# Squares of two LayerNorm units from TensorE to ScalarE and VectorE, and x of chunk 0 sent for behind LoRA's last part

## The chip, the cores and the metric

One Trainium2 chip, all 8 cores. Each core computes 1024 of the 8192 tokens (batch b, half h of its 2048) and writes them alone; nothing passes between cores inside the launch. The metric is the device time of the slowest core in microseconds, the median of the runs. For each program there is also one profiled execution, with its own time and the trace of every core; rows are those of the slowest core (core 7) where nothing else is said.

## The reference

One layer on x of shape (4, 2048, 4096), float32:

```python
def _layernorm(x, axis=-1, eps=1e-5):
    m = jnp.mean(x, axis=axis, keepdims=True)
    v = jnp.var(x, axis=axis, keepdims=True)
    return (x - m) / jnp.sqrt(v + eps)
...
q = q.reshape(b, s, 32, 128).transpose(0, 2, 1, 3).reshape(b, 8, 4, s, 128).transpose(0, 2, 1, 3, 4)   # q = x @ wq
scores = jnp.einsum('bghqd,bhdk->bhqk', q, k) / jnp.sqrt(128)     # sums over the 4 query heads g of a group
values = jnp.einsum('bhqk,bhkd->bhqd', softmax(scores), v)        # k = x @ wk, v = x @ wv: 8 heads
...
x = x + values @ wo                          # of layernorm(x)
x = x + base_out + delta                     # of layernorm(x): x @ kernel + bias, LoRA chosen by gate, shared LoRA
```

Since the scores are summed over the four query heads of a group ahead of the softmax, the kernel adds up wq's four parts and works with 8 heads of Q. LayerNorm's mean is taken off x, which is kept as bf16; the factor 1/sqrt(var + eps) is applied to the rows of K, Q and V when they leave PSUM.

## The kernel before, in words

The program is written engine by engine (run_sync, run_gpsimd, run_vector, run_scalar, run_tensor), each a fixed order of instructions with semaphores between them. No planner sets an order: it is written out by hand. What stands behind a wait in one engine's list waits too.

**Phase one: LayerNorm units and K, V jobs.** x of the batch is cut in 8 units of 256 tokens (units 0 to 3 are the other core's half, 4 to 7 the own half), laid out features by tokens. Each unit has four groups of 128 x 2048 float32 (8 feature blocks of 256 tokens), 1 MB each, loaded by SP (line 307) into stgA, stgB or stgC; units 4 to 7 all go through stgA. For a unit u: VectorE adds up the features (unit_sum, lines 596 to 612: a tree 1024, 512, 256 wide), TensorE's mean(u) makes the mean by a product with a matrix of 1/4096 (line 912), VectorE takes it off and writes bf16 xc (unit_centre, line 566, v_c counts the groups), TensorE's gram(u) multiplies each 128-token block with itself over 32 feature blocks, 64 matmuls of 128x128 (line 925, t_g), VectorE keeps the diagonal by a product with the identity (unit_diag, line 573, v_d), TensorE's variance(u) sums it over the partitions (lines 930 to 932, t_v), ScalarE takes the root (unit_sd, lines 814 and 815, a_sd) and VectorE the reciprocal (unit_rstd, line 581, v_r). Between these stand the jobs of K and V: kq (line 962) and vv (line 976), each 32 matmuls into one of six PSUM banks in turn, copied out by VectorE (kq_copy) or ScalarE (v_copy, line 824). The order in which TensorE meets them is the list at the end of run_tensor's first part: after mean(4), jobs 10 to 13, gram(4), 14, 15, variance(4), then the V jobs from 16 on with mean(5) behind job 22, gram(5) behind 26, variance(5) behind 28, mean(6) behind 34. SP loads group g of unit u > 3 when the group that was in its place has been centred (line 302).

**Weights.** POOL issues the weight slices, float32 cast to bf16, into a ring of five places (slice_in, line 384, two halves each; a slice waits until the jobs of the one before it in its place are done), parts of wq that VectorE adds up (part_in, line 392, two places; QADD_AT sets at which step VectorE adds) and parts of wo that VectorE sums (wo_sum_in, line 408, WSUM_AT). POOL's order is written out by hand too. Later POOL loads wo itself, 8 tiles (lines 508 and 511: four when job Q(7, 0) is done, four when the last job is).

**Attention.** 64 steps t, of which each makes scores, max, Exp, the transposes and the product with V for one 128-token block of one head (VectorE: line 723 and 728). Between them stand, by tables, the own K, Q and V jobs (FILL), VectorE's additions (line 757 for q parts, 737 for wo's sum) and, from step 25 on, one LoRA step k = t - 25 of 32 (LORA_AT, lines 766 and 769): it adds one part of A or B, weighed by the gate, to lacc. SP loads the parts, two places in turn (line 322): part k waits until step k - 2 is done (v_l). Step 31 is followed by the cast and by mB.

**The Wo product.** From step 58 the first items of the list WO go between the attention's steps: the mean of the product, then 32 feature tiles for chunk 0 (512 tokens) and 32 for chunk 1 (line 1083). VectorE adds x of the chunk (line 707) from eight tiles xt0, filled by x0_in (line 293): the first eight are sent for in SP's LoRA loop behind part 28, each later one when its place is free. Then come the second LayerNorm (squares on ScalarE, line 852, summed by POOL, line 526) and, from about 1017 us, 64 products with the kernel matrix (line 1177), which TensorE runs one behind the other until the end.

Of the kernel before, what the change touches and what calls it, by code (L numbers as in the profile page):

```python
# [9 lines left out]
AF = mybir.ActivationFunctionType  # L10
# [131 lines left out]
def build_nc():  # L142
# [111 lines left out]
    with contextlib.ExitStack() as stx:  # L254
# [32 lines left out]
        p_q2 = mk("p_q2")  # L287
        a_z, v_z = mk("a_z"), mk("v_z")

        def run_sync(e):
            def x0_in(m):
                e.dma_start(out=xt0[m % 8][:, :], in_=xres[0, m // 4][:, (m % 4) * 512:(m % 4 + 1) * 512]).then_inc(d_x0[m % 8], 16)

            e.dma_start(out=idn[:, :], in_=ident).then_inc(d_id, 16)
            for u in range(8):
                for g in range(4):

                    if u == 3:
                        e.wait_ge(v_c, g + 1)  # L300
                    elif u > 3:
                        e.wait_ge(v_c, 4 * (u - 1) + g + 1)
                    if u in (1, 2) and g == 0:

                        e.wait_ge(d_w[0 if u == 1 else 3][0], 16)
                    sem = (d_xb if u == 1 else d_xb2 if u == 2 else d_x)[g]
                    e.dma_start(out=STG[u][g][:, :], in_=xln[u][:, g * 2048:(g + 1) * 2048]).then_inc(sem, 16)
                if u == 0:
                    e.dma_start(out=gate_s, in_=gate_i).then_inc(d_small, 16)
                    e.dma_start(out=bias_s, in_=bias_i).then_inc(d_small, 16)  # L310
            for k in range(32):
                b = k % 2
                if k < 2:
                    e.wait_ge(v_ws, 17)
                else:
                    e.wait_ge(v_l, k - 1)
                if k == 18:
                    e.wait_ge(v_lo, 1)
                    e.dma_start(out=s_la, in_=lbf[:, :]).then_inc(d_lo[0], 16)
                if k == 22:  # L320
                    e.wait_ge(d_lo[0], 16)
                e.dma_start(out=lst[b][:, :], in_=(lat, lbt)[k // 16][k % 16]).then_inc(d_lst[b], 16)
                if k == 28:

                    e.wait_ge(t_job, JOB[("V", 3, 7, 1)] + 1)
                    e.wait_ge(v_qa, 42)
                    for m in range(8):
                        x0_in(m)
            e.wait_ge(v_lo, 2)
            e.dma_start(out=s_lb.rearrange("r (a c) -> (r a) c", a=4), in_=lbf[:, :]).then_inc(d_lo[1], 16)  # L330

            for n in range(32):
                e.wait_ge(v_xn, n + 1)
                e.dma_start(out=s_xnew[n], in_=xt0[n % 8][:, :]).then_inc(d_x0s[n % 8], 16)
                m = n + 5
                if 8 <= m < 32:
                    e.wait_ge(v_c2, m - 7)
                    e.wait_ge(d_x0s[m % 8], 16 * (m // 8))
                    x0_in(m)
                if n == 24:  # L340
                    e.wait_ge(t_o, 64)
                    for i in (0, 1):
                        e.dma_start(out=xt1[i][:, :], in_=xres[1, i]).then_inc(d_x1[i], 16)
                if n == 28:
                    for i in (2, 3):
                        e.dma_start(out=xt1[i][:, :], in_=xres[1, i]).then_inc(d_x1[i], 16)
            e.wait_ge(d_lo[1], 16)
            for i in (4, 5):
                e.dma_start(out=xt1[i][:, :], in_=xres[1, i]).then_inc(d_x1[i], 16)
            for i in range(8):  # L350
                e.wait_ge(d_x0s[i], 64)
            e.wait_ge(v_c2, 32)
            for i in (6, 7):
                e.dma_start(out=xt1[i][:, :], in_=xres[1, i]).then_inc(d_x1[i], 16)

            e.wait_ge(t_wo, 48)
            e.dma_start(out=A3[:, :, 0:32], in_=s_la.rearrange("p (kc r) -> p kc r", r=32)).then_inc(d_la, 16)
            e.dma_start(out=B_cat[0:32, :], in_=s_lb).then_inc(d_la, 16)
            e.wait_ge(t_wo, 64)
            e.wait_ge(t_v2, 2)  # L360
            for m in range(8):
                e.dma_start(out=xnb[m][:, :], in_=s_xnew[m]).then_inc(d_xn[m], 16)
            for o in range(32):
                e.wait_ge(v_y, 2 * o + 1)
                e.dma_start(out=out[0, o], in_=xnb[o % 8][:, :]).then_inc(d_out0[o % 8], 16)
                if 1 <= o < 25:
                    m = o + 7
                    e.wait_ge(d_out0[m % 8], 16 * (m // 8))
                    e.dma_start(out=xnb[m % 8][:, :], in_=s_xnew[m]).then_inc(d_xn[m % 8], 16)
                e.wait_ge(v_y, 2 * o + 2)  # L370
                e.dma_start(out=out[1, o], in_=x1(o)).then_inc(d_out1, 16)
            for i in range(8):
                e.wait_ge(d_out0[i], 64)
            e.wait_ge(d_out1, 512)

        def run_gpsimd(e):
# [68 lines left out]
            wo_sum_in(3)  # L446
            part_in(2, 4)
            slice_in(26)
            slice_in(27)
            wo_sum_in(4)  # L450
            part_in(2, 5)
            wo_sum_in(5)
            wo_sum_in(6)
            slice_in(29)
# [89 lines left out]
        def run_vector(e):  # L544
# [24 lines left out]

            def unit_diag(u):  # L570

                e.wait_ge(t_g, u + 1)
                e.tensor_tensor(accq.rearrange("p (a t) -> p a t", a=2), psO[:, 0:256].rearrange("p (a t) -> p a t", a=2),
                                idn[:, :].unsqueeze(1).to_broadcast([128, 2, 128]), ALU.mult).then_inc(v_d, 1)

            def unit_rstd(u):
                e.wait_ge(a_sd, u + 1)
# [80 lines left out]
            for n in (5, 6, 7):  # L658
                kq_copy(n)
            unit_centre(4)  # L660
            for n in range(8, 13):
                kq_copy(n)
            unit_diag(4)
            for n in range(13, 16):
                kq_copy(n)
            e.wait_ge(v_kq, 16)
# [1 line left out]
            unit_sum(5)  # L668
            unit_mean(5)
            unit_centre(5)  # L670
            unit_diag(5)
            unit_sum(6)
            unit_rstd(5)
            unit_mean(6)
# [131 lines left out]
        def run_scalar(e):  # L806
# [18 lines left out]
                             AF.Identity, scale=rC[:, rc:rc + 1]).then_inc(a_v, 1)  # L825

            e.wait_ge(v_one, 2)
            for u in range(5):
                unit_sd(u)
            n0 = JOB[("V", 0, 0, 0)]  # L830
            for n in range(n0, N_PH1):
                v_copy(n)
                if n - n0 == 14:
                    unit_sd(5)
            for n in (0, 1, 2, 3):
# [73 lines left out]
        def run_tensor(e):  # L909
# [17 lines left out]

            def variance(u):
                e.wait_ge(v_d, u + 1)
                e.matmul(psO[:, 0:256], onesf[:, :], accq[:, :], start=True, stop=True)  # L930
                e.matmul(psO[:, 256:257], accq[:, 0:128], onesf[:, 0:1], start=True, stop=True)
                e.matmul(psO[:, 257:258], accq[:, 128:256], onesf[:, 0:1], start=True, stop=True).then_inc(t_v, 1)
# [83 lines left out]
            mean(4)  # L1016
            for n in range(10, 14):
                kq(n)
            gram(4)
            for n in (14, 15):  # L1020
                kq(n)
            variance(4)
            for n in range(16, N_PH1):
                vv(n)
                if n == 22:
                    mean(5)
                if n == 26:
                    gram(5)
                if n == 28:
                    variance(5)  # L1030
                if n == 34:
# [264 lines left out]
```

## Time and profile before

| | us |
|---|---|
| median of 3 runs (lowest to highest) | 1495.0 (1494.67 to 1495.02) |
| profiled execution, its own time | 1493.93 |
| its span, slowest core (cores: 1481.9 to 1492.4) | 1492.4 |
| TensorE busy in the span | 1383.1 (93%) |
| VectorE, ScalarE, POOL busy | 731.5, 311.0, 209.6 |

The span is the time from the first to the last instruction of a core. A busy share says little by itself here: TensorE is the engine that is nearly always busy, so what counts is where it is not and what it does where it is. A row of a timeline has the start, the duration, the engine, the line of the kernel and what is written from what; in brackets stands how long the engine had been idle before and what ended that. In the waits a row reads who waited, for whom, how long in total, how often and the longest. In the rows on DMA issues the last number is the median time from issue to landing.

### The profile page before, as it was taken

How to read it: one execution, taken by the hardware profiler on the slowest of the kernel's cores; microseconds unless marked ns; L12 is line 12 of the kernel's file. 1: busy time of each engine (PE TensorE's matmuls, PEld its weight loads, DVE VectorE, ACT ScalarE, POOL GpSimd, SP SyncE). 2: the span in 40 equal slices, each digit the busy share in tenths (PEclk: the TensorE clock that was granted, in tenths of full speed). 3: DMA queues.
4: the chain of work that ended last, by engine and by line, in shares of the span. 5: the costliest groups of instructions: out<-in, count | busy, mean ns of one | idle time of the engine just before them, and what ended most of it. 6: DMA issues, size and time to landing. Idle time of an engine off the chain costs nothing.

```text
span 1492.4 us, 25006 instructions; the slowest of 8 cores (1481.9 to 1492.4 us)
## 1 busy us (share of the span) xinstructions
PE 1383.1 (93%) x9592; PEld 838.8 (56%) x9592; DVE 731.5 (49%) x772; ACT 311.0 (21%) x471; POOL 209.6 (14%) x286
## 2 busy tenths in 40 slices
PE   2789999999999999999999079999999999999998
PEld 1678589876676577576655045444444444444443
DVE  5686353233556787676774168696222112211221
ACT  0000011110444444444544046232000000000000
POOL 0001000110111111010000005686000000000000
PEclk9899999999999999999999589999999999999999
DMA  8949928892988997886948906868856666566521
GB/s 207 247 141 200 224 59 171 131 208 44 153 147 137 164 166 141 185 167 140 195 115 146 205 35 203 250 169 134 197 124 139 120 136 132 118 140 124 114 64 43
DMA packets 73664, 221.35 MB, mean 148 GB/s; under 512 B 15888, under 2 KB 15888, under 8 KB 67344
## 3 DMA queue, kind: packets, MB, share of 16 engines
q0 software_dynamic: 35264, 117.98, 48.4%
q1 hardware_dynamic: 38288, 101.78, 21.5%
q8 instruction: 82, 1.34, 0.4%
q14 instruction: 30, 0.25, 0.1%
HBM read 312.01 MB, written 25.69 MB: 226 GB/s over the span
## 4 chain that ended last, share of the span: by engine, by line
PE 79%; DMA 11%; DVE 3%; another core or an unknown queue 3%; issue 2%; ACT 1%; POOL 0%; SPq 0%; DVEq 0%; ACTq 0%; POOLq 0%
PE psS L1177 19%; PE psF L962 13%; PE psF L1177 10%; PE psF L976 6%; PE psS L976 4%; PE psS L962 4%; PE psF L1083 4%; PE psS L1115 4%; PE psS L1083 3%; DMA ring<-wk 3%; PE psO L1145 3%; DMA qt<-wq 2%; DMA ring<-wq 2%; DVE stats L723 2%
## 5 line engine op out<-in xcount | busy, mean ns | idle before, releaser
L962 PE MATMUL psF<-xc,ring 128*128 128x512 bf16 (+1 forms) x1184 | 262.5, 369 | 4.6 <-DMA ring<-wk 4.6
L962 PEld LDWEIGHTS psF<-xc,ring 128*128 128x128 bf16 x1184 | 113.2, 99 | 112.7 <-issue 5.7
L723 DVE TENSOR_REDUCE stats<-psS 128x1 f32<-128x2048 f32 x64 | 146.3, 2286 | 17.8 <-PE psS L1115 17.1
L1177 PE MATMUL psS<-xc,kbuf 128*128 128x512 bf16 x672 | 148.5, 379 | 0.0
L889 ACT ACTIVATE P_tm<-psS,stats 128x2048 bf16<-128x2048 f32 x64 | 125.9, 1967 | 87.1 <-DVE stats L723 84.8
L798 DVE TENSOR_TENSOR psS<-psS,rB 128x512 f32<-128x512 f32 x42 | 29.4, 699 | 233.5 <-PE psS L1180 233.5
L976 PE MATMUL psF<-ring,xc 128*128 128x256 bf16 x1184 | 138.7, 273 | 0.0
L976 PEld LDWEIGHTS psF<-ring,xc 128*128 128x128 bf16 x1184 | 114.6, 98 | 16.5
L1177 PEld LDWEIGHTS psS<-xc,kbuf 128*128 128x128 bf16 x672 | 65.7, 98 | 79.3
L962 PE MATMUL psS<-xc,ring 128*128 128x256 bf16 (+1 forms) x672 | 98.9, 309 | 6.3 <-DVE xc L566 6.3
L976 PE MATMUL psS<-ring,xc 128*128 128x256 bf16 x864 | 96.3, 273 | 0.0
L526 POOL TENSOR_TENSOR accq<-accq,sq 128x512 f32<-128x512 f32 x62 | 89.5, 1444 | 33.6 <-ACT sq L852 26.4
L1177 PE MATMUL psS<-xc_1b,kbuf 128*128 128x512 bf16 x420 | 94.1, 379 | 0.0
L976 PEld LDWEIGHTS psS<-ring,xc 128*128 128x128 bf16 x864 | 84.4, 98 | 9.9
L962 PEld LDWEIGHTS psS<-xc,ring 128*128 128x128 bf16 x672 | 68.0, 102 | 35.6 <-issue 8.7
L1145 PE MATMUL psO<-V_oth,PT 128*128 128x128 bf16 x512 | 40.2, 223 | 49.2 <-DVE PT L728 49.1
L515 POOL DMA_DIRECT2D kbuf<-ker x64 | 34.0, 534 | 358.0 <-PE psS L1180 229.8
L1177 PE MATMUL psF<-xc,kbuf 128*128 128x512 bf16 x352 | 77.8, 379 | 0.0
L798 DVE TENSOR_TENSOR psF<-psF,rB 128x512 f32<-128x512 f32 x22 | 15.4, 699 | 117.1 <-PE psF L1180 117.1
L1177 PEld LDWEIGHTS psS<-xc_1b,kbuf 128*128 128x128 bf16 x420 | 41.1, 98 | 49.5
L884 ACT ACTIVATE PT<-psT 128x1024 bf16<-128x1024 bf16 x64 | 65.6, 1024 | 14.9 <-PE psT L1128 14.9
L566 DVE TENSOR_TENSOR xc<-stgA,acc 128x2048 bf16<-128x2048 f32 x24 | 53.4, 2286 | 24.5 <-PE psF L976 24.0
(142 smaller groups left out, 1658.1 us busy)
## 6 DMA issues: line engine op xcount, KB each, us to landing
kbuf<-ker POOLq DMA_DIRECT2D x64, 512.0 KB, 7.7
stgA<-xln SPq DMA_DIRECT2D x24, 1024.0 KB, 15.2
qt<-wq POOLq DMA_DIRECT2D x42, 512.0 KB, 9.9
ring<-wk POOLq DMA_DIRECT2D x32, 512.0 KB, 11.5
ring<-wv POOLq DMA_DIRECT2D x32, 512.0 KB, 12.8
ring<-wq POOLq DMA_DIRECT2D x22, 512.0 KB, 12.0
wsb<-wo POOLq DMA_DIRECT2D x16, 512.0 KB, 10.9
lst<-lat SPq DMA_DIRECT2D x16, 512.0 KB, 7.5
```

What stands on the lines that cost most here:

```text
L526: ins = e.tensor_tensor(accq2[:, :], accq2[:, :], sq2[n % 2][:, :], ALU.add)
L566: e.tensor_tensor(xc[:, LN_SLOT[u], g * 8:(g + 1) * 8, :], STG[u][g].rearrange("p (kc t) -> p kc t", t=256), acc[:, :].unsqueeze(1).to_bro ...
L723: e.tensor_reduce(nmx[:, t % 2:t % 2 + 1], psS[:, :], AX.X, ALU.max, negate=True).then_inc(v_mx, 1)
L798: mine(e.tensor_tensor(src, src, rB[:, c * 512:(c + 1) * 512], ALU.mult))
L884: e.activation(PT[0][:, :], psTb[:, :], AF.Copy).then_inc(a_cp, 1)
L889: e.activation(P_tm[t % 2][:, :], psS[:, :], AF.Exp, bias=nmx[:, t % 2:t % 2 + 1], accum_out=sexp[:, t % 2:t % 2 + 1]).then_inc(a_e, 1)
L962: ins = e.matmul(dst, ring[w][:, kc * 128:(kc + 1) * 128], x, start=(kc == 0), stop=(kc == 31))
L976: ins = e.matmul(bank(BANK[n])[:, 0:256], xc[:, LN_SLOT[unit], kc, (t % 2) * 128:(t % 2 + 1) * 128], ring[SLOT[s]][:, (kc % 16) * 256:(kc ...
L1083: ins = e.matmul(dst, wo_sb[ft // 4][:, (ft % 4) * 1024 + kc * 128:(ft % 4) * 1024 + (kc + 1) * 128], O_fm[kc][:, c * 512:(c + 1) * 512], ...
L1115: ins = e.matmul(psS[:, n * 512:(n + 1) * 512], Q_own[h % 2][:, qt * 128:(qt + 1) * 128], k, start=True, stop=True)
L1145: ins = e.matmul(psO[:, 0:128], PT[blk // 8][:, (blk % 8) * 128:(blk % 8 + 1) * 128], V_blk(blk, h * 128, (h + 1) * 128), start=(blk == 0) ...
L1177: e.matmul(bank(Y_BANK[n]), kbuf[o % 5][:, kc * 128:(kc + 1) * 128], xc2(c, kc), start=(kc == 0), stop=False)
```

## The change

TensorE no longer computes gram(4) and gram(5). Instead ScalarE squares the centred bf16 values of units 4 and 5, one activation for each group of 2048 columns, and writes them as float32 into the places of stgA that held this unit's x. VectorE adds them up in place by a tree (1024, 512, 256) and over the groups into accq, four sums a unit in place of one product with the identity; variance then works on accq as before. For unit 4 the squares stand ahead of ScalarE's unit_sd(4), and VectorE's sums between its copies of K jobs 10, 11 and 12; for unit 5 the squares stand behind the V copies 7 to 10, and VectorE's sums behind unit_centre(5). SP's loads of units 5 and 6 wait for the sums (v_sx, for the last group v_d) where they waited for the centring (v_c). Units 6 and 7 keep their products.

SP sends for the first eight x tiles of chunk 0 behind LoRA's part 31 instead of part 28; only the last four of them wait for v_qa. On POOL's queue slice 27 goes behind wo's sum part 4 and wq's part (2, 5).

```diff
@@ run_sync
                     if u == 3:
                         e.wait_ge(v_c, g + 1)
+                    elif u in (5, 6):
+                        if g < 3:
+                            e.wait_ge(v_sx, 3 * (u - 5) + g + 1)
+                        else:
+                            e.wait_ge(v_d, u)
                     elif u > 3:
                         e.wait_ge(v_c, 4 * (u - 1) + g + 1)
@@ run_sync, LoRA's parts
                 e.dma_start(out=lst[b][:, :], in_=(lat, lbt)[k // 16][k % 16]).then_inc(d_lst[b], 16)
-                if k == 28:
-                    e.wait_ge(t_job, JOB[("V", 3, 7, 1)] + 1)
+            e.wait_ge(t_job, JOB[("V", 3, 7, 1)] + 1)
+            for m in range(8):
+                if m == 4:
                     e.wait_ge(v_qa, 42)
-                    for m in range(8):
-                        x0_in(m)
+                x0_in(m)
@@ run_gpsimd
             slice_in(26)
-            slice_in(27)
             wo_sum_in(4)
             part_in(2, 5)
+            slice_in(27)
             wo_sum_in(5)
@@ run_vector
             def unit_diag(u):
-                e.wait_ge(t_g, u + 1)
+                e.wait_ge(t_g, u + 1 if u < 4 else u - 1)
...
+            def unit_sq(u, g):
+                s = STG[u][g]
+                e.wait_ge(a_sx, 4 * (u - 4) + g + 1)
+                for w in (1024, 512):
+                    mine(e.tensor_tensor(s[:, 0:w], s[:, 0:w], s[:, w:2 * w], ALU.add))
+                    settle()
+                if g == 0:
+                    e.wait_ge(t_v, u)
+                    ins = e.tensor_tensor(accq[:, :], s[:, 0:256], s[:, 256:512], ALU.add)
+                else:
+                    mine(e.tensor_tensor(s[:, 0:256], s[:, 0:256], s[:, 256:512], ALU.add))
+                    settle()
+                    e.wait_ge(v_sx, 3 * (u - 4) + g)
+                    ins = e.tensor_tensor(accq[:, :], accq[:, :], s[:, 0:256], ALU.add)
+                ins.then_inc(v_sx if g < 3 else v_d, 1)
...
             unit_centre(4)
-            for n in range(8, 13):
+            for n in (8, 9, 10):
                 kq_copy(n)
-            unit_diag(4)
+            unit_sq(4, 0)
+            unit_sq(4, 1)
+            kq_copy(11)
+            unit_sq(4, 2)
+            unit_sq(4, 3)
+            kq_copy(12)
...
             unit_centre(5)
-            unit_diag(5)
+            for g in range(4):
+                unit_sq(5, g)
@@ run_scalar
-            for u in range(5):
+            def unit_square(u, g):
+                e.wait_ge(v_c, 4 * u + g + 1)
+                e.activation(STG[u][g].rearrange("p (kc t) -> p kc t", t=256), xc[:, LN_SLOT[u], g * 8:(g + 1) * 8, :],
+                             AF.Square).then_inc(a_sx, 1)
+            for u in range(4):
                 unit_sd(u)
+            for g in range(4):
+                unit_square(4, g)
+            unit_sd(4)
             n0 = JOB[("V", 0, 0, 0)]
             for n in range(n0, N_PH1):
                 v_copy(n)
+                if 7 <= n - n0 < 11:
+                    unit_square(5, n - n0 - 7)
                 if n - n0 == 14:
                     unit_sd(5)
@@ run_tensor
             def variance(u):
                 e.wait_ge(v_d, u + 1)
+                if u in (4, 5):
+                    e.wait_ge(a_sd, u)
...
             for n in range(10, 14):
                 kq(n)
-            gram(4)
             for n in (14, 15):
                 kq(n)
             variance(4)
...
-                if n == 26:
-                    gram(5)
                 if n == 28:
                     variance(5)
```

## Rows read from the trace of the kernel before

**Rows 1.** The page, the span in 40 slices of 37.3 us: TensorE and its granted clock

```profile
PE   2789999999999999999999079999999999999998
...
PEclk9899999999999999999999589999999999999999
```

**Rows 2.** Waits of TensorE, 140 to 372 us, then 790 to 880 us: total, times, longest

```profile
PE psF L962 <- DMA ring<-wk: 0.6, 1, 0.6
...
PE psO L1145 <- DVE PT L728: 43.5, 4, 38.5
```

**Rows 3.** The chain of waits in order of time: start us, us, what

```profile
229.08 3.57 PE psO L925 x64
...
462.74 20.71 DMA qt<-wq
...
812.65 41.27 another core or an unknown queue
```

**Rows 4.** VectorE in order of time: start us, us, what [idle before, releaser]

```profile
215.78 8.90 DVE L566 TENSOR_TENSOR xc<-stgA,acc 128x2048 bf16<-128x2048 f32 x4
...
483.55 1.22 DVE L757 TENSOR_TENSOR ring<-ring,qt 128x2048 bf16<-128x2048 bf16 x1 [5.31 <-DMA qt<-wq]
...
548.81 1.23 DVE L757 TENSOR_TENSOR ring<-ring,qt 128x2048 bf16<-128x2048 bf16 x1 [0.32 <-DMA qt<-wq]
...
854.08 1.28 DVE L769 SCALAR_TENSOR_TENSOR lacc<-lst,stats,lacc 128x1024 f32<-128x1024 f32 x1 [41.43 <-DMA lst<-lbt]
...
867.03 1.28 DVE L769 SCALAR_TENSOR_TENSOR lacc<-lst,stats,lacc 128x1024 f32<-128x1024 f32 x1
...
885.48 0.69 DVE L707 TENSOR_TENSOR xt<-xt,psF 128x512 f32<-128x512 f32 x1 [1.54 <-PE psF L1083]
```

**Rows 5.** SP's queue in order of time, 790 to 860 us

```profile
792.52 5.71 SPq L293 DMA_DIRECT2D xt<-xres  x8
798.32 57.45 SPq L322 DMA_DIRECT2D lst<-lbt  x3
```

**Rows 6.** DMA issues at 779, 786, 792.5, 797, 457.6, 458.7, 224.9: KB, us to landing

```profile
lst<-lbt SPq DMA_DIRECT2D x1, 512.0 KB, 3.3
...
lst<-lbt SPq DMA_DIRECT2D x1, 512.0 KB, 14.5
...
xt<-xres SPq DMA_DIRECT2D x1, 256.0 KB, 21.0
...
xt<-xres SPq DMA_DIRECT2D x2, 256.0 KB, 54.7
...
ring<-wk POOLq DMA_DIRECT2D x2, 512.0 KB, 11.3
...
ring<-wv POOLq DMA_DIRECT2D x2, 512.0 KB, 17.1
...
stgA<-xln SPq DMA_DIRECT2D x1, 1024.0 KB, 20.8
```

**Rows 7.** TensorE in order of time: mean(5), variance(5), mean(6)

```profile
214.15 0.60 PE L912 MATMUL psT<-acc,onesf 128*128 128x256 f32 x2
...
239.47 0.60 PE L930 MATMUL psO<-accq,onesf 128*128 128x256 f32 x2
...
261.23 0.60 PE L912 MATMUL psT<-acc,onesf 128*128 128x256 f32 x2
```

**Rows 8.** Groups of instructions by shape, 0 to 450 us

```profile
L599 DVE TENSOR_TENSOR sc<-sc,stgA 128x1024 f32<-128x1024 f32 x18 | 22.0, 1224 | 9.5 <-DMA stgA<-xln 8.0 <-DVE sc L599 0.3 <-DVE sc L596 0.2
L889 ACT ACTIVATE P_tm<-psS,stats 128x2048 bf16<-128x2048 f32 x10 | 19.7, 1968 | 1.0 <-DVE stats L723 1.0
...
L604 DVE TENSOR_TENSOR sc<-sc 128x512 f32<-128x512 f32 x5 | 3.5, 692 | 0.9 <-DVE sc L599 0.5
...
L608 DVE TENSOR_TENSOR acc<-sc 128x256 f32<-128x256 f32 x5 | 2.1, 425 | 0.9 <-DVE sc L604 0.9
```

**Rows 9.** 540 to 550 us: engines' busy time, PEclk, DMA share, GB/s

```profile
540.00:550.00 10.00, 10.00 (x108) 8.61 (x106) 8.06 (x8) 4.86 (x9) 1.58 (x3) 1.00 1.05 169
```

More of the change, by code:

```diff
@@ L288, in build_nc @@
         a_z, v_z = mk("a_z"), mk("v_z")
+        a_sx, v_sx = mk("a_sx"), mk("v_sx")
         def run_sync(e):
```

## Prediction, made before the changed kernel was run

 So two kinds of gain are possible: less TensorE work where it is busy without a break, and the hole. The waits of TensorE by stretch [rows 2] sort them: from 140 to 372 us it waited 0.6 us for a transfer and next to nothing else, so a matmul less there is time less; from 790 to 880 it waited 43.5 us in 4 pieces for VectorE's copy into PT. The chain of waits in order of time [rows 3] has 41.27 us at 812.65 without an owner. VectorE's timeline [rows 4] gives it one: the LoRA step at 854.08 sat 41.43 us until its part (lst) landed. SP's queue [rows 5] says why that part: from 792.52 the eight x tiles of chunk 0 were issued, and the late part is the first one behind them, at 798.32. The landings [rows 6] complete it. A part alone lands in 3.3 us; the part just ahead of the x tiles took 14.5, beside wo's loads from POOL's queue, and so came at about 806.6; the first x tile took 21.0 (813.5) and the last 54.7 (852.9). The late part is behind all eight, so it had to come last. It starts 41 us of idling on every engine.
>
> The sum is made against the profiled execution: 1493.9 us, its slowest core's span 1492.4 and 1.5 around it. The median of the three runs is 1495.0, 1.1 above; I carry the difference over unchanged.
>
> **The tile products.** Removed are gram(4) and gram(5), 64 matmuls of 128x128 each, 3.57 us on the chain [rows 3], in a stretch where TensorE never waits: 7.1 us. Added on its path is only variance's wait. For unit 4 that costs nothing: VectorE's sums stand between the copies of K jobs 10 to 12 and have over 10 us of TensorE's K work as cover; if that went, each us late would be one of TensorE. The copies of jobs 11 and 12 come up to 6 us later, but a bank is written again only six jobs on; the same covers ScalarE's V copies behind a square. VectorE's two products with the identity (0.4 us each) go as well.
>
> For unit 5 the cover is gone. mean(5) starts at 214.15 - 3.57 = 210.6, centring starts 1.6 us behind mean as now (215.78 against 214.15) and lasts 8.9 [rows 4, 7], until 221.1. Then four groups of sums: 1.22 + 0.69 + 0.42 us with 0.17 between dependent ones for the first, another 0.42 + 0.17 for the other three [rows 8]: 2.7 + 3 x 3.3 = 12.4 us. ScalarE's squares are not what ends this: one of 2048 columns takes about 2.0 us (the Exp of that size, 1968 ns [rows 8]) and the four follow the V copies, one every 3.5 us, from about 215.6, the last done by about 228.1, before VectorE comes to it. The sums end at 233.5; TensorE reaches variance(5) at 239.47 - 7.14 = 232.3 [rows 7] and waits some 1.4 us with the semaphore's time. Bounds: 0, and 4 if the squares take twice as long. The term is **-5.7**.
>
> SP's loads of units 5 and 6 now wait for the sums rather than the centring, and everything of SP's queue is behind them, x of unit 7 too. Unit 5's last group goes out at about 171, 15 us later than now. By the 20.8 us of unit 6's last group, the longest of that place [rows 6], it lands at 192, its adds (four of 0.7) end by 195 and the unit's by 203; mean(5) is due at 210.6: covered. Unit 6's last group goes out at 233.5 instead of 224.9, when it landed at 245.7. By the same 20.8 it lands at 254.3, its adds end at 258, and mean(6), due at 261.23 - 5.7 = 255.5 [rows 7], waits 2 to 3. But those 20.8 us were the pile of four groups and the V slices' halves, issued around 219; the halves now start 3.6 us earlier, the groups later, and the bytes are the same, so the pile is through at about 246 again and nothing waits. I take 0 and keep 3 for the range.
>
> **Slice 27 behind part (2,5) on POOL's queue.** The part was issued at 462.74 and took 20.7 us [rows 3, 6]; VectorE waited 5.31 us for it [rows 4]. Ahead of it were slice 26's halves (11.3 us) and slice 27's, issued 1 us behind (17.1 us) [rows 6]: two halves take 17.1 + 1 - 11.3 = 6.8 us. Without them the part lands at 483.4 - 6.8 = 476.6, before VectorE asks (483.55 - 5.31 = 478.2): 5.3 us. Slice 27 is issued some 5 us later, and its first job stands several steps of attention on: nothing (without that cover, up to 5); wo's next load keeps its place behind all three. But the transfers are then the next limit: at 548.81 VectorE already waited 0.32 us for a part, in a stretch where the engines of DMA are at 1.05 [rows 4, 9]. That part's place in the queue was set by transfers that hardly paused since 457; of the pauses I count about 2.5 us that can close. So VectorE waits there about 3 us more. Net **-2.3**, between 0 (no pause closes) and -5.3 (the queue keeps up).
>
> **LoRA's last parts and x of chunk 0.** SP's queue loses eight issues (5.7 us [rows 5]) ahead of parts 29 to 31; its waits for t_job and for v_qa are long fulfilled, and the next thing behind the tiles in its order, the store of LoRA's second sum, waits for step 31 anyway. Part 28 lands at 806.6 as now. Part 29 takes the place of the first x tile, 7.0 us behind it, plus 1 for twice the bytes (half of a part alone is at most 1.7): 814.6, against a VectorE that is ready at 812.65: 2.0 us of wait. Part 30 goes out when step 28 is done, lands 8 later, 822.6; a step is 6.5 us (854.08 to 867.03 is two [rows 4]), so VectorE asks at 821.1: 1.5. Part 31 the same: 1.5. In place of 41.4 stand 5.0: **-36.4**. Ends: 41.4 if every part lands as when alone, and 17 if each takes 14.5 behind the one before (waits of 8.5, 8 and 8).
>
> The x tiles are late next. They go out from about 816 and begin behind part 31, at 830.6; the first lands 7.0 later, 837.6. The first add of the Wo product stood at 885.48 [rows 4], so now at 849.1: 11 us to spare. The others follow faster as wo runs out: the whole pile was through at 853.9 before, and parts 30 and 31, inside it now, add at most 3.3 each: 860.5 for the eighth. Three Wo items go to a step, so the eighth add is over two steps (13 us) behind the first, 862. I count 0; all eight only at the end would be 11.4. The half clock behind the hole goes with it: 0 to 2 us more, counted as 0. The rest, from the first Wo add to the end, is TensorE's own row of matmuls and moves as it is.
>
> Sum: 5.7 + 2.3 + 36.4 = 44.4; 1493.9 gives 1449.5 and the median **1450.6**.
>
> **Rivals.** (a) The LoRA parts land almost as when alone, since a queue's turn is short: no wait at parts 29 to 31, 5 us more, 1445.6. Speaks for it: 3.3 us alone. Against: part 28 had no x tile ahead of it and took 14.5 [rows 6]. The Trainium skill's page DMA: Bandwidth & Descriptors (SWDGE vs HWDGE vs iDMA) has an engine change queue at packet boundaries, a packet preferably at most 4096 bytes, which would give SP's queue about half of the engines; the row for part 28 speaks against it here. Chance 0.12.
> (b) x of chunk 0 is the late one: all tiles land at the end of the pile, 860.5, the first Wo add waits 11.4, 1462. For it: the last x tile took 54.7 us. Against: the first took 21.0, so they do not come together. 0.13.
> (c) The change does not do what it says at this place: wo's loads, not the x tiles, hold the parts back. Three parts at 14.5 behind each other, 24.5 us of wait in place of 5: 1470. Against: eight x tiles landed in 39.4 us, 5.6 each. 0.07.
> (d) Phase one gives nothing: x of unit 6 or the sums of unit 5 hold TensorE back by what the products cost: 1456. 0.08.
> (e) Slower: the x tiles are sent for behind the last part, and were they still out when the rest is ready, each us past 849.1 is one of the end; from 893.5 on the kernel is slower than before (tiles at 900 give 1501). Against it: nothing else is queued from 860. 0.02.
>
> **Numbers.** My forecast has 0.56, with 1446 to 1455 as its own range; 0.02 is left for nothing at all happening. With (a), (b) and (d) inside, and the bounds of slice 27 and of unit 6, the range is 1442 to 1463; outside are (c), (e) and a full 41.4 with every other bound at its good end. A measurement tells 0.2% (3 us) from no change. Faster 0.96, within it 0.02, slower 0.02.
>
> **What would show it.** Right: no product of unit 4 or 5 on TensorE; a wait of 1 to 2 us at variance(5), and attention starting 5 to 6 us earlier; no wait of VectorE at 478 and a wait of some 3 near 540; at LoRA's steps 29 to 31 waits of 1 to 3 us each; the first x tile landed before the first Wo add; no half clock near 840. Wrong: a wait of over 8 us on any LoRA step; VectorE's Wo adds waiting for x; TensorE waiting at mean(6); a wait at 540 as long as the one that went.

## The result, and the profile after

The changed kernel takes 1448.8 us (median of 4 runs, 1447.7 to 1449.5), against 1495.0 for the kernel before beside it (4 runs): 0.9689 of it, interval 0.9672 to 0.9706, 46.2 us less. The prediction was 1450.6. The profiled execution took 1449.1; its slowest core, core 6, has a span of 1447.6, 44.8 less than that of core 7 (1492.4), from which [rows 3, 4] were read. In these runs one core of each neighbouring pair is some 6 to 11 us longer than the other, and which one changes from run to run; so single times of two kernels are compared here by the slowest core, and sums by ratios or by means over the eight cores of the profiled executions. Some executions are longer, with one die or both at a lower granted clock; the ratios leave them out, and of such a profile only cores of the other die are read.

The page's slices, TensorE and its granted clock, against [rows 1]:

```profile
PE   2789999999999999999999699999999999999998
...
PEclk9899999999999999999999899999999999999999
```

The slice at 0 is now a 6, and where the clock had a 5 and an 8 it has one 8. Finer stretches say more than the slices. TensorE's busy time, those of PEld, DVE, ACT and POOL, its granted clock, DMA share and GB/s:

```profile
800.00:810.00 10.00, 6.93 (x61) 4.08 (x58) 5.67 (x6) 4.17 (x6) 0.86 (x2) 1.00 1.03 195
810.00:820.00 10.00, 6.49 (x47) 4.57 (x48) 5.10 (x6) 5.39 (x8) 1.26 (x3) 0.66 1.00 201
820.00:830.00 10.00, 3.44 (x38) 2.50 (x36) 6.60 (x13) 3.62 (x5) 0.00 (x0) 0.79 1.02 175
830.00:840.00 10.00, 10.00 (x52) 4.86 (x51) 3.98 (x4) 3.12 (x4) 0.00 (x0) 0.87 1.00 189
```

The hole is gone, but TensorE is still idle for some 13 us between 800 and 830, and its clock is at the lower of its two levels (1.2 GHz) for a part of 810 to 840. TensorE's waits from 780 to 960 us (us in total, times, longest), against the 43.5 of [rows 2]:

```profile
PE psO L1185 <- DVE PT L759: 7.7, 5, 4.7
...
PE psO L1139 <- ACT On L910: 1.4, 2, 0.7
```

VectorE in order of time, against [rows 4]:

```profile
211.99 8.90 DVE L574 TENSOR_TENSOR xc<-stgA,acc 128x2048 bf16<-128x2048 f32 x4
220.80 2.02 DVE L589 TENSOR_TENSOR stgA<-stgA 128x1024 f32<-128x1024 f32 x2
...
232.52 0.43 DVE L598 TENSOR_TENSOR accq<-accq,stgA 128x256 f32<-128x256 f32 x1 [0.17 <-DVE stgA L595]
...
473.20 1.22 DVE L788 TENSOR_TENSOR ring<-ring,qt 128x2048 bf16<-128x2048 bf16 x1
...
516.25 1.22 DVE L788 TENSOR_TENSOR ring<-ring,qt 128x2048 bf16<-128x2048 bf16 x1 [3.10 <-DMA qt<-wq]
...
797.34 1.28 DVE L800 SCALAR_TENSOR_TENSOR lacc<-lst,stats,lacc 128x1024 f32<-128x1024 f32 x1 [2.58 <-DMA lst<-lbt]
...
805.81 1.28 DVE L800 SCALAR_TENSOR_TENSOR lacc<-lst,stats,lacc 128x1024 f32<-128x1024 f32 x1 [2.52 <-DMA lst<-lbt]
...
813.83 1.28 DVE L800 SCALAR_TENSOR_TENSOR lacc<-lst,stats,lacc 128x1024 f32<-128x1024 f32 x1 [1.35 <-DMA lst<-lbt]
...
821.41 1.28 DVE L800 SCALAR_TENSOR_TENSOR lacc<-lst,stats,lacc 128x1024 f32<-128x1024 f32 x1 [1.63 <-DMA lst<-lbt]
...
838.90 0.69 DVE L738 TENSOR_TENSOR xt<-xt,psF 128x512 f32<-128x512 f32 x1 [1.54 <-PE psF L1123]
...
847.72 0.69 DVE L738 TENSOR_TENSOR xt<-xt,psF 128x512 f32<-128x512 f32 x1 [1.21 <-DMA xt<-xres]
```

Read from the top: unit 5's centring, then its sums, 220.80 to 232.95. The wait of 5.31 us for a part of Wq is gone (473.20), and one of 3.10 stands at 516.25. The last four LoRA steps (28 to 31) wait 2.58, 2.52, 1.35 and 1.63. Before, step 29 waited the 41.43 us, steps 30 and 31 not at all, and step 28 already 3.02:

```profile
806.70 1.28 DVE L769 SCALAR_TENSOR_TENSOR lacc<-lst,stats,lacc 128x1024 f32<-128x1024 f32 x1 [3.02 <-DMA lst<-lbt]
```

The first Wo add stands at 838.90, 46.6 earlier, and the fourth waits 1.21 for its x tile. TensorE at unit 5's variance, where two matmuls stood without a wait at 239.47 [rows 7]:

```profile
233.19 0.67 PE L973 MATMUL psO<-accq,onesf 128*128 128x256 f32 x2 [0.93 <-DVE accq L598]
```

ScalarE, the last of unit 5's squares and the first of the second LayerNorm:

```profile
225.80 1.90 ACT L861 ACTIVATE stgA<-xc 128x2048 f32<-128x2048 bf16 x1
...
852.25 1.15 ACT L893 ACTIVATE sq<-xc 128x512 f32<-128x512 bf16 x2 [4.22 <-DMA s_lb<-lbf]
```

SP's queue, against [rows 5], and the landings of what was issued from 780 to 845 us (KB each, median us to landing), against [rows 6]:

```profile
782.96 24.54 SPq L330 DMA_DIRECT2D lst<-lbt  x4
807.59 6.47 SPq L295 DMA_DIRECT2D xt<-xres  x8
823.57 0.33 SPq L338 DMA_DIRECT2D s_lb<-lbf  x1
```

```profile
lst<-lbt SPq DMA_DIRECT2D x4, 512.0 KB, 14.6
xt<-xres SPq DMA_DIRECT2D x8, 256.0 KB, 38.8
...
s_lb<-lbf SPq DMA_DIRECT2D x1, 256.0 KB, 28.6
```

The parts are now ahead of the x tiles and land some 14.6 us after their issue. Part 28 took 14.2 with nothing of SP's ahead of it; the three behind it, of which each is issued while the one before is in flight, landed 8.5, 8.0 and 7.6 us apart. The x tiles take a median of 38.8 us, 41.3 before, and only the store is behind them. The last row is a thing that the prediction had passed over: the store of LoRA's second sum has the x tiles ahead of it now, takes 28.6 us, and ScalarE's first square waits 4.22 us for it (line 890; lbf and sq2 lie at the same address).

### The profile page after: what moved, and what is told of

It reads as the page before. It is cut to its first block, busy times and chain, and to the rows that moved or that the text cites. A ratio compares the mean times of both kernels' runs of the same rounds, so it can differ in the third digit from the quotient of the medians.

```text
span 1447.6 us, 24828 instructions; the slowest of 8 cores (1433.7 to 1447.6 us)
## 1 busy us (share of the span) xinstructions
PE 1374.5 (95%) x9464; PEld 831.5 (57%) x9464; DVE 752.2 (52%) x800; ACT 325.6 (22%) x479; POOL 210.0 (15%) x286
## 4 chain that ended last, share of the span: by engine, by line
PE 77%; DMA 15%; DVE 3%; issue 2%; ACT 1%; POOL 0%; SPq 0%; DVEq 0%; ACTq 0%; POOLq 0%
PE psS L1217 20%; PE psF L1005 13%; PE psF L1217 11%; PE psF L1019 7%; PE psS L1005 4%; PE psS L1019 4%; PE psS L1123 4%; DMA ring<-wk 4%; PE psF L1123 3%; PE psS L1155 3%; PE psO L1185 3%; DMA qt<-wq 2%; DMA ring<-wq 2%; DMA lst<-lbt 2%; DMA s_lb<-lbf 2%
## 5 line engine op out<-in xcount | busy, mean ns | idle before, releaser
L925 ACT ACTIVATE PT<-psT 128x1024 bf16<-128x1024 bf16 x64 | 65.6, 1024 | 14.4 <-PE psT L1168 14.4
L759 DVE COPY PT<-psT 128x1024 bf16<-128x1024 bf16 x64 | 44.0, 687 | 47.2 <-PE psT L1174 47.1
L574 DVE TENSOR_TENSOR xc<-stgA,acc 128x2048 bf16<-128x2048 f32 x24 | 53.4, 2286 | 24.5 <-PE psF L1019 24.0
## 6 DMA issues: line engine op xcount, KB each, us to landing
ring<-wk POOLq DMA_DIRECT2D x32, 512.0 KB, 11.9
```

The source lines that it names most:

```text
L574: e.tensor_tensor(xc[:, LN_SLOT[u], g * 8:(g + 1) * 8, :], STG[u][g].rearrange("p (kc t) -> p kc t", t=256), acc[:, :].unsqueeze(1).to_bro ...
L759: e.tensor_copy(PT[1][:, :], psTb[:, :]).then_inc(v_cp, 1)
L925: e.activation(PT[0][:, :], psTb[:, :], AF.Copy).then_inc(a_cp, 1)
```

## The experiments

Ratios are to the kernel before, timed beside each run on the same chip (medians there from 1492.6 to 1494.2), with their 95% intervals.

**The three parts of the change, each alone.** First the kernel before with x of chunk 0 alone moved behind part 31:

```diff
-                if k == 28:
-                    e.wait_ge(t_job, JOB[("V", 3, 7, 1)] + 1)
-                    e.wait_ge(v_qa, 42)
-                    for m in range(8):
-                        x0_in(m)
+            e.wait_ge(t_job, JOB[("V", 3, 7, 1)] + 1)
+            for m in range(8):
+                if m == 4:
+                    e.wait_ge(v_qa, 42)
+                x0_in(m)
```

> The kernel before with one part of the change: the eight x tiles of chunk 0 sent for behind LoRA's part 31. Theory (the place in SP's queue held the parts back): the wait of 41 us at LoRA's step 29 becomes waits of 1 to 3 us at steps 29 to 31, the first Wo add comes 36 to 39 us earlier, the time falls by 35 to 39 us, to about 1458. Rival (the transfers' bytes, wo's above all, hold them back, whatever the order): a wait of over 20 us stays, spread over the steps, and the time falls by less than 20.

Measured: 0.9762 (0.9747 to 0.9777), 35.5 us less. Its waits at steps 28 to 31, in VectorE's order of time:

```profile
806.05 1.28 DVE L769 SCALAR_TENSOR_TENSOR lacc<-lst,stats,lacc 128x1024 f32<-128x1024 f32 x1 [1.72 <-DMA lst<-lbt]
814.59 1.28 DVE L769 SCALAR_TENSOR_TENSOR lacc<-lst,stats,lacc 128x1024 f32<-128x1024 f32 x1 [2.58 <-DMA lst<-lbt]
822.59 1.28 DVE L769 SCALAR_TENSOR_TENSOR lacc<-lst,stats,lacc 128x1024 f32<-128x1024 f32 x1 [1.33 <-DMA lst<-lbt]
830.05 1.28 DVE L769 SCALAR_TENSOR_TENSOR lacc<-lst,stats,lacc 128x1024 f32<-128x1024 f32 x1 [1.51 <-DMA lst<-lbt]
```

The small waits stand there with the order on SP's queue alone, without the other two parts. Next the changed kernel with that order and slice 27's place put back, so that the squares alone remain:

```diff
-            wo_sum_in(4)
-            part_in(2, 5)
             slice_in(27)
+            wo_sum_in(4)
+            part_in(2, 5)
```

> The kernel before with one part of the change: the squares of units 4 and 5 on ScalarE, summed by VectorE, with SP's loads of units 5 and 6 waiting for the sums. Theory: TensorE loses two products of 3.57 us and waits 0.9 to 1.4 us at variance(5); attention starts 5.7 to 6.3 us earlier and all of it stays to the end: 1489. Rival (given back in attention, where the transfers are near their limit): attention starts earlier all the same, but the end moves by less than 3 us.

Measured: 0.9968 (0.9955 to 0.9980), 4.8 us less. VectorE's first addition of a part of Wq, where attention starts, is 6.1 us earlier than in the run above on the same chip (371.9 against 378.0, means over the cores). That is the theory, though the interval, 3.0 to 6.7 us, does not shut out the rival's bound of 3. And slice 27's move alone (the same lines in the kernel before, the other way about):

> The kernel before with one part of the change: slice 27 behind part (2,5) on POOL's queue. Theory (the wait at step 12 goes, most of the rest comes back a few steps later since the transfers hardly pause): VectorE's wait of 5.3 us near 480 goes, one of 2.5 to 3.5 us appears at one of steps 16 to 20, the end moves by 1.5 to 3 us: 1492 to 1493.5. Rival (the queue keeps up): no new wait over 1 us and the end moves by 5 us: 1490.

Measured: 0.9971 (0.9961 to 0.9980), 4.3 us less. The time lies nearer to the rival's 5 than to the theory's 1.5 to 3, but the rival's waits do not hold: on core 2 the old wait is gone and a new one of over 1 us has come, as the theory had it, in VectorE's order of time:

```profile
519.81 1.23 DVE L757 TENSOR_TENSOR ring<-ring,qt 128x2048 bf16<-128x2048 bf16 x1 [2.62 <-DMA qt<-wq]
...
544.17 1.23 DVE L757 TENSOR_TENSOR ring<-ring,qt 128x2048 bf16<-128x2048 bf16 x1 [0.16 <-DMA qt<-wq]
```

The product of the three ratios is 0.9703, that of the whole change 0.9689: within the intervals the parts add up.

**Is slice 27 worth as much in the changed kernel?** Its slowest core had seemed to say 1.8 to 2.2. The changed kernel with slice 27 back in its old place:

> The changed kernel with slice 27 back in its old place on POOL's queue, all else as changed. It settles what that move is worth: alone it read 4.3 us by its ratio (0.9971), in the changed kernel's own trace 1.8 to 2.2. If it is worth about 2 there, the time stands at 0.9689 + 0.0014 = 0.9703 of the kernel before; if it keeps the 4.3 that it had alone, at 0.9718. In the trace a wait of about 5 us for a part of Wq is back near step 14, and the one of 3.1 near 516 is gone.

Measured: 0.9721 (0.9706 to 0.9736), 0.0032 or 4.8 us over the changed kernel; the two intervals just touch. The old wait is back:

```profile
479.25 1.22 DVE L788 TENSOR_TENSOR ring<-ring,qt 128x2048 bf16<-128x2048 bf16 x1 [5.07 <-DMA qt<-wq]
```

And with it the clock: on core 0 of this kernel, whose wait is 5.84 us at 477.81, TensorE's busy time and granted clock (columns as above) are

```profile
475.00:485.00 10.00, 3.89 (x26) 2.33 (x26) 6.07 (x6) 2.43 (x3) 0.53 (x1) 0.83 1.06 173
485.00:495.00 10.00, 9.95 (x64) 5.16 (x63) 6.83 (x7) 3.62 (x5) 0.53 (x1) 0.83 1.03 174
```

and on core 0 of the changed kernel

```profile
475.00:485.00 10.00, 10.00 (x80) 5.77 (x78) 8.98 (x7) 4.00 (x6) 1.06 (x2) 1.00 1.03 165
```

The addition behind the old wait stands 9.8 us earlier there, at 468.04, so this stretch is to be laid beside 485 to 495: behind the wait 64 matmuls fill a stretch in which the changed kernel does 80. The wait costs once as idling and again as clock. The distances between VectorE's additions of parts of Wq (the 11th to the 20th), as means over the eight cores, sort it out in us:

| from addition to addition | before | slice 27 undone | changed |
|---|---|---|---|
| 11 to 12 (the old wait) | 12.99 | 13.08 | 8.39 |
| 12 to 13 (behind it) | 25.50 | 25.41 | 23.79 |
| 14 to 15 (the new wait) | 8.03 | 8.04 | 9.58 |
| 16 to 20, the four together | 40.07 | 39.95 | 40.69 |

In the changed kernel -4.6 for the wait, -1.7 behind it, +1.55 and +0.6 given back: -4.2. That the 1.7 are the clock's shows core by core. Before, core 5 alone keeps a clock of 1.00 behind its wait, and takes 23.79 us from the 12th to the 13th addition, as all eight cores of the changed kernel do (23.78 to 23.79). The other seven, whose clock falls, take 24.67 to 26.26. What had misled was the one core that was read: its new wait is 3.10, the longest of the eight, of which five stay below 2.

**The wait at unit 5's variance.** One V job more ahead of it:

```diff
-                if n == 28:
+                if n == 29:
                     variance(5)
```

> The changed kernel, with variance(5) one V job later on TensorE. Theory (the 0.9 us in which TensorE waits there is all that the sums on VectorE cost): the wait goes, attention starts 0.9 us earlier, and the time moves by -0.9, less than can be told from no change: 1447 to 1449.5. Rival (a later variance makes unit 5's root late for the own V jobs): a new wait at or behind the own V jobs of TensorE, and no gain.

Measured: 0.9686 (0.9672 to 0.9699), the same; the 0.9 us in question can't be told from none. The wait is gone from TensorE's order of time, and the rival's did not come: TensorE's waits for own V copies are 1.6 us on two of the eight cores and were 1.2 on the same two in the changed kernel.

```profile
234.00 0.60 PE L973 MATMUL psO<-accq,onesf 128*128 128x256 f32 x2
```

**What held the late part: order in the queue, or bytes.** The changed kernel with the x tiles one part earlier (behind k == 29, as the lines above have them behind 28):

> The changed kernel, with the x tiles sent for behind LoRA's part 29 in place of part 31. Theory (whatever stands behind the eight tiles in SP's queue waits for them): the long wait is back, now at step 30, 28 to 34 us; the time is that of the changed kernel plus 26 to 31: 1475 to 1480. Rival (bytes, not order): waits at steps 29 to 31 stay at 1 to 3 us and the time within 4 us of the changed kernel's 1448.8.

Measured: 0.9890 (0.9876 to 0.9904), 0.0201 or 30 us over the changed kernel. The whole wait has moved to the part behind the tiles, and steps 28 and 29 keep theirs (2.70, 2.34):

```profile
845.08 1.28 DVE L800 SCALAR_TENSOR_TENSOR lacc<-lst,stats,lacc 128x1024 f32<-128x1024 f32 x1 [34.16 <-DMA lst<-lbt]
851.04 1.28 DVE L800 SCALAR_TENSOR_TENSOR lacc<-lst,stats,lacc 128x1024 f32<-128x1024 f32 x1
```

Then the x tiles sent for early again, but from ScalarE's queue, two in each of steps 52 to 55 (SP's eight issues are taken out; not shown):

```diff
+                if 52 <= t < 56:
+                    e.wait_ge(t_job, JOB[("V", 3, 7, 1)] + 1)
+                    e.wait_ge(v_qa, 42)
+                    for m in (2 * (t - 52), 2 * (t - 52) + 1):
+                        e.dma_start(out=xt0[m][:, :], in_=xres[0, m // 4][:, (m % 4) * 512:(m % 4 + 1) * 512]).then_inc(d_x0[m], 16)
```

> The changed kernel, with the x tiles issued by ScalarE, two at a time in steps 52 to 55 of attention, so that they go while LoRA's parts 28 to 31 are on SP's queue, as in the kernel before, but on a queue of their own. Theory (the place in one queue is what counts, and the queues take turns): no wait over 5 us at LoRA's steps; each part waits at most 1 us longer for one more turn, the x tiles land before their adds; ScalarE's eight issues cost up to 4 us ahead of Exp: 1447 to 1454. Rival (the x tiles' bytes beside wo's and the parts' hold the parts back): a wait of over 15 us at one LoRA step, 1465 or more.

Measured: 0.9706 (0.9691 to 0.9722), the same as the changed kernel. Issued from 783.7 to 810.1 us, the tiles were in flight beside the parts, and no LoRA step waits long:

```profile
797.02 1.28 DVE L794 SCALAR_TENSOR_TENSOR lacc<-lst,stats,lacc 128x1024 f32<-128x1024 f32 x1 [4.13 <-DMA lst<-lbt]
805.97 1.28 DVE L794 SCALAR_TENSOR_TENSOR lacc<-lst,stats,lacc 128x1024 f32<-128x1024 f32 x1 [2.99 <-DMA lst<-lbt]
814.92 1.28 DVE L794 SCALAR_TENSOR_TENSOR lacc<-lst,stats,lacc 128x1024 f32<-128x1024 f32 x1 [2.29 <-DMA lst<-lbt]
823.34 1.28 DVE L794 SCALAR_TENSOR_TENSOR lacc<-lst,stats,lacc 128x1024 f32<-128x1024 f32 x1 [2.46 <-DMA lst<-lbt]
```

The bytes cost 3.8 us here (11.9 us of waits in place of 8.1; as means over the cores 10.1 in place of 6.8); the place in one queue had cost 34. Part 30, issued at 798.38, landed at 814.8, ahead of the two tiles that ScalarE had issued at 790 and that took 30.7 us: what was issued before it on another queue did not hold it.

**What is left: wo's loads.** POOL's first four wo loads (issued at 781 to 783) held until the eight x tiles have landed:

```diff
             e.wait_ge(t_job, JOB[("Q", 7, 0, 1)] + 1)
+            for m in range(8):
+                e.wait_ge(d_x0[m], 16)
             for i in (0, 1, 6, 7):
```

> The changed kernel, with POOL's first loads of wo waiting until the eight x tiles have landed. Theory (what is left of the waits at LoRA's steps 28 to 31, 8.1 us, and the wait for the fourth x tile, 1.2 us, is the turn that wo's loads take): parts land in 3 to 5 us, no wait over 1 us at these steps, 7 to 9 us gained if wo still comes in time: 1440 to 1442. Rival (wo's loads become the late ones, since they start some 20 us later and take 60): TensorE waits for a wo tile in the Wo product, 5 to 15 us, and the time is 1445 to 1458.

Measured: 0.9790 (0.9771 to 0.9809), 15 us over the changed kernel. All waits of the LoRA steps were gone, so wo's loads are what makes a part take 14.6 us. TensorE's waits from 770 to 960 us have the loss elsewhere:

```profile
PE psF L1125 <- DVE xt L740: 13.0, 1, 13.0
...
PE psF L1125 <- DMA wo_sb<-wo: 3.8, 1, 3.8
```

The 3.8 us are wo itself, as the rival had it. The 13.0 are not: VectorE, for which TensorE waited, stood at its ninth Wo add for the first x tile of the second round.

```profile
868.50 0.69 DVE L740 TENSOR_TENSOR xt<-xt,psF 128x512 f32<-128x512 f32 x1 [19.85 <-DMA xt<-xres]
```

SP sent for that tile at 840.04, while the eight loads of wo, now issued from 810.9 to 815.6, were in flight. TensorE's long wait there is 13.0 to 19.5 us on every core.

Two shorter holds, in place of that wait on the tiles one on VectorE's count of LoRA steps, v_l, at 30 and at 29:

> The changed kernel with POOL's first wo loads held until LoRA's step 29 is done (some 17 us later than now), so that parts 28 to 30 have no wo beside them. Theory (the loads of wo are what makes the LoRA parts take 14 to 16 us): the waits at steps 28 and 29, 2.6 and 2.5 us, are gone, that at step 30 too, and only part 31 lies beside wo; 5 to 6.5 us less, 0.965 of the kernel before, if wo and x are still in time. Rival (wo has no time to give, as when it stood behind x of chunk 0 and cost 11): its pieces or the x tiles behind it come late, TensorE waits for them and the gain is given back: 0.969 to 0.975.

> The same with POOL's first wo loads held only until step 28 is done, some 10 us later than now: parts 28 and 29 land without wo beside them, 30 and 31 with it. Theory: the waits at steps 28 and 29 go (5.1 us), those at 30 and 31 stay or grow by 1: 4 us less, 0.966. Rival (wo has no time to give): 0.968 to 0.972.

Measured: 0.9801 (0.9783 to 0.9820) and 0.9762 (0.9749 to 0.9776), 17 and 11 us over the changed kernel. Both had the waits at steps 28 to 30 gone, and both gave back more than that, only in part where the rivals had it: in the second VectorE waited 9.9 us for x tiles among its first eight adds. ScalarE of the first, with v_l at 30, in order of time:

```profile
863.74 1.15 ACT L894 ACTIVATE sq<-xc 128x512 f32<-128x512 bf16 x2 [25.27 <-DMA s_lb<-lbf]
```

and TensorE behind it:

```profile
865.29 0.26 PE L1140 MATMUL psO<-idn,On 128*128 128x128 bf16 x1 [22.51 <-ACT On L911]
```

It is the store of LoRA's second sum, behind the x tiles on SP's queue, that now came last: 50.0 us from issue to landing. To test that, the store was taken off SP's queue and issued by ScalarE, in the changed kernel and in the one with v_l at 29:

```diff
-            e.wait_ge(v_lo, 2)
-            e.dma_start(out=s_lb.rearrange("r (a c) -> (r a) c", a=4), in_=lbf[:, :]).then_inc(d_lo[1], 16)
...
+                if t == 57:
+                    e.wait_ge(v_lo, 2)
+                    e.dma_start(out=s_lb.rearrange("r (a c) -> (r a) c", a=4), in_=lbf[:, :]).then_inc(d_lo[1], 16)
```

> The changed kernel with the store of LoRA's second sum issued by ScalarE (behind its copy of step 57) and so no longer behind the x tiles in SP's queue. In the changed kernel this store takes 28.6 us in place of 2.0, and ScalarE's first square behind the Wo product waits 4.2 us for it. Theory (the store is a second order in the queue that the change brought, and a small part of what was given back behind LoRA): the store lands in some 11 us, ScalarE's wait is gone, 0 to 2 us less: 0.9675 to 0.969 of the kernel before. Rival (ScalarE has the time, the fourth x tile is what gives 1.8 back): the same as the changed kernel, 0.969, with the wait for the fourth x tile unchanged.

> The run with wo behind step 28 (0.9762) with the store of LoRA's second sum moved to ScalarE's queue as well. There ScalarE waited 16.3 us for that store, and TensorE 11.0 for ScalarE. Theory (this store, not wo's pieces, was what made that run slower): TensorE's 11 us go, 0.969 of the kernel before. Rival (x tiles and wo are late there by themselves: VectorE waited 3.7, 3.8 and 2.5 us for x tiles): the waits for x grow in place of it, 0.973 to 0.977.

Measured: 0.9693 (0.9626 to 0.9761) and 0.9712 (0.9650 to 0.9773). The runs scattered, and neither interval tells anything of 2 us apart, so the profiles are read. In the first the store lands in 14.7 us and ScalarE does not wait for it any more; but the fourth x tile is later than it was:

```profile
846.61 0.69 DVE L736 TENSOR_TENSOR xt<-xt,psF 128x512 f32<-128x512 f32 x1 [2.90 <-DMA xt<-xres]
```

That speaks for the rival in the time: the profiled execution, 1448.9, is the changed kernel's. The wait for the fourth x tile was not unchanged, though, but longer (2.90 against 1.21). In the second, TensorE's 11.0 us of waiting for ScalarE fell to 0.7, and the waits for x tiles rose from 9.9 us (3.65, 3.78, 2.45) to 13.2:

```profile
844.60 0.69 DVE L737 TENSOR_TENSOR xt<-xt,psF 128x512 f32<-128x512 f32 x1 [5.72 <-DMA xt<-xres]
851.22 0.69 DVE L737 TENSOR_TENSOR xt<-xt,psF 128x512 f32<-128x512 f32 x1 [4.46 <-DMA xt<-xres]
```

The profiled execution took 1453.0, against 1458.5 with the store on SP's queue: the store was some half of the loss. As means over the cores the first eight Wo adds take 18.6 us in the changed kernel, 35.1 with v_l at 29 and 30.1 with the store moved as well; the rest goes with the waits for x tiles. Between the ends of that pile (parts, wo, x and the store) each order tried only moved the lateness; none was faster than the changed kernel.

## Why the prediction was right, and where it was not

**What bounds it** held: one late part behind eight tiles made the hole. The waits answer for it in both directions: 35.5 us by the order of the queue alone, and a wait of 34.16 where one part was left behind the tiles.

**The tile products**, -5.7. Measured -4.8 (3.0 to 6.7) alone; the first addition of attention comes 5.5 us earlier by the mean over the cores (378.5 to 373.0). The working held nearly line by line: a square 1.90 us where the Exp had let me write 2.0, sums until 232.95 where I had 233.5, a wait of 0.93 us in place of 1.4. The Trainium skill's page ScalarE: Activation LUTs (Step-by-step: what each stage is for) has all functions go at the same 0.833 ns an element, by an estimate 1.7 us for these 2048 columns; the trace has 1.90 for Square and 1.97 for Exp, 0.2 to 0.3 above it and near each other. x of units 5 and 6 was covered as forecast, mean(6) at 255.02 against 255.5.

**Slice 27**, -2.3. This is the step that failed, by its size: -4.3 alone, 4.8 when undone, -4.2 by the table. Two terms of it were mis-sized and one was missing. The wait that went is 4.6 by the means over the cores, 5.3 on the core that was read. "VectorE waits there about 3 us more" came to 2.2, and at 516, not near 540. And nothing was put down for the clock that falls behind a wait of 5 us: 1.7. The prediction had counted a lower clock only at the large hole, where the page's slices show it.

**LoRA's last parts**, -36.4. Measured -35.5 (33.3 to 37.8) alone. Parts 29 to 31 wait 5.5 us together, predicted 5.0, each part some 8 us behind the one before. Step 28's wait, which the working leaves as it is, was 3.02 us and is 2.58. Rival (a) was to show no wait, and did not come. By the Trainium skill's page DMA: Bandwidth & Descriptors (SWDGE vs HWDGE vs iDMA), where an engine goes round its queues and changes at packet boundaries, an estimate is half of the engines for a part beside wo, some 7 us from the 3.3 alone. The trace is near that for parts 29 to 31 (8.5, 8.0 and 7.6 us apart) and not for part 28 (14.2). Rival (c), wo's loads as the holder, has a part in this (the last 8 us of waits go when wo is held back), but not the 24.5 that it priced.

**The x tiles**, 0. The first add was in time, as predicted; the fourth waited 1.21 us, and the first eight adds spread over 19.7 us in place of 17.95. That is the slowest core; by the means over the cores it is 18.6, so 0.7 were given back, a small part of rival (b)'s 11.4. The half clock behind the hole, counted at 0 of 0 to 2, gave little: by the means the last LoRA step is 47.5 earlier and the first Wo add 47.8. "No half clock near 840" was wrong: the clock is still at 0.66 to 0.87 from 810 to 840, behind waits of 1.4 to 2.6 us at four steps in a row.

**Passed over.** "The store of LoRA's second sum waits for step 31 anyway" is true of its issue and not of its landing: 2.0 us before, 28.6 after. It cost little in this change (ScalarE's 4.22 us, TensorE's 1.4 for ScalarE where it was 0.7), but it came last in one of the orders tried next, and was some half of the loss in another.

The three parts alone, by their ratios, sum to 4.8 + 4.3 + 35.5 = 44.6, against 46.2 between the medians of the whole change; what is left over lies within the intervals. The traces split it as means over the eight cores, whose spans shrink by 47.3 us: 5.5 up to attention, 4.2 among Wq's parts, 0.7 from there to step 28, 37.2 from step 28 to step 31, 0.3 to the first Wo add, 0.7 given back in the first eight adds, 0.2 behind them. Against 5.7, 2.3 and 36.4, slice 27's term is the one that was far off; its surplus of 1.9 is as large as what the forecast of the median missed by, 1.8.

## What to carry to other kernels

In these runs what stood behind the eight x tiles in SP's queue had to wait for them, a part (41.43 and 34.16 us of waiting) and a small store (28.6 us to land in place of 2.0) alike. So before moving transfers in a queue, list all that is then behind them, with who waits for each landing. A wait of a few us on the path is to be priced with the clock that TensorE loses behind it (here 0.9 to 2.5 us on seven of eight cores), which slices of 37 us hide and stretches of 10 us show. And a wait for a transfer is to be averaged over the cores before it goes into a sum.

## What was not expected of the hardware

The clock fell behind waits as short as these: of the eight cores before, all but one (whose wait was 3.66 us, the shortest) have a granted clock of 0.66 to 0.83 from 485 to 495 us, behind the wait near 478. With slice 27 undone, waits of 3.40 to 3.60 us had 0.83 behind them. In the changed kernel three of eight have 0.83 to 0.85 behind the one at 516, those three with waits of 2.15 to 3.10. At 516 it costs less: from the 15th to the 20th addition those three take 48.8 to 49.3 us, the other five 48.3 to 48.7.

A load of 512 KB that lands in 3.3 us alone took 14.2 beside POOL's wo loads with nothing of its own queue ahead of it, over four times as long, and the next three came one every 8 us, while x tiles in a third queue added 3.8 us to four steps together. The Trainium skill's page DMA: Bandwidth & Descriptors (Issuing engines are not separate DMA queues) has it that starting transfers from several engines saves only the time to initiate them. Here the x tiles ahead of part 30 on SP's queue cost 30 us, and the same bytes from ScalarE's queue nothing that shows. They were also issued two a step there, over 26 us. Part 30 landed ahead of tiles issued 8 us before it, so the queue counts; how much the spreading adds, no run here tells.
